# Attention with a relative-position band: the order of the key tiles, and the width of the band's last transposed piece

**Trace summary.** One profiled execution on the slowest core, in us unless ns is written; L12 is line 12 of the kernel. 1 busy time (PEld: TensorE's weight loads), 2 busy tenths in 40 slices (PEclk: granted clock), 3 DMA queues, 4 the chain that ended last, 5 costly groups with the idle time before them and its releaser, 6 DMA issues. The chain is left out here.

```text
span 2498.2 us, 40581 instructions
## 1 busy us (share of the span) xinstructions
PE 1884.3 (75%) x12452; PEld 1086.7 (43%) x12453; DVE 1748.9 (70%) x2390; ACT 1260.0 (50%) x2426; POOL 1075.7 (43%) x1388
## 2 busy tenths in 40 slices
PE   3788888874209999213799898999988888666995
PEld 2466666674105555112333333333333333444774
DVE  3377777785709999456988888988888886442443
ACT  2688888872102222010466666666666666411442
POOL 2388888891453333553333233323322221236442
PEclk8789898985659999656899999999999999768998
DMA  6232233225011111115455445545554441201124
GB/s 195 70 98 94 93 91 92 94 89 179 29 43 34 35 35 36 44 39 185 144 169 167 147 147 161 158 137 159 159 159 134 136 132 54 70 24 54 55 58 130
DMA packets 262890, 257.86 MB, mean 103 GB/s; under 512 B 22809, under 2 KB 213082, under 8 KB 262458
## 3 DMA queue, kind: packets, MB, share of 16 engines
q1 hardware_dynamic: 243962, 233.68, 30.6%
q0 software_dynamic: 8384, 17.25, 2.2%
q10 hardware_dynamic: 10368, 4.72, 0.7%
HBM read 151.69 MB, written 103.90 MB: 102 GB/s over the span
## 5 line engine op out<-in xcount | busy, mean ns | idle before, releaser
L2149 ACT ACTIVATE at_prob<-at_T 128x512 f32<-128x512 f32 x1024 | 555.5, 595 | 315.6 <-PE at_T L2063 224.5
L2211 DVE TENSOR_REDUCE at_part<-at_S 128x2 f32<-128x1024 f32 x512 | 616.3, 1221 | 11.0
L374 POOL TENSOR_TENSOR all_XN<-mb_h,mb_Crep 128x1024 f32<-128x1024 f32 x128 | 301.3, 2366 | 73.9 <-DVE mb_h L571 67.7
L2135 PE MATMUL at_AC<-at_prob,a_Vg 128*32 128x512 f32 x2048 | 272.7, 604 | 0.3 <-ACT at_prob L2149 0.2
L2063 PE MATMUL at_T<-all_ident,a_slab 128*128 128x128 f32 x1408 | 224.7, 286 | 0.0
L2209 DVE TENSOR_TENSOR at_S<-at_S,a_slab 128x400 f32<-128x400 f32 (+4 forms) x320 | 153.0, 478 | 82.7 <-PE at_S L2037 63.8
L2063 PEld LDWEIGHTS at_T<-all_ident,a_slab 128*128 128x128 f32 x1408 | 148.8, 141 | 79.9 <-issue 79.9
L1176 POOL TENSOR_TENSOR e_hid<-e_t,e_sl 128x512 f32<-128x512 f32 x72 | 91.1, 1265 | 191.3 <-ACT e_sl L1149 191.3
L467 ACT ACTIVATE mb_ub<-mb_uT,mb_BT 128x256 f32<-128x256 f32 x352 | 149.2, 496 | 38.6 <-DVE mb_uT L535 38.6
L1951 POOL TENSOR_TENSOR a_slab<-a_slab,at_qe 128x32 f32<-128x32 f32 x128 | 31.4, 246 | 314.3 <-DMA a_slab<-skew 309.8
L696 PE MATMUL mb_Y<-all_ident,all_XN 128*128 128x128 f32 x1024 | 146.4, 296 | 26.4 <-POOL all_XN L374 26.1
(11 more groups left out here) (284 smaller groups left out, 3937.7 us busy)
## 6 DMA issues: line engine op xcount, KB each, us to landing
skew<-at_qe SPq DMA_DIRECT2D x128, 400.0 KB, 3.1
a_slab<-skew SPq DMA_DIRECT2D x128, 400.0 KB, 3.6
mb_Crep<-mamba_bc SPq DMA_DIRECT2D x128, 256.0 KB, 3.1
mb_Brep<-mamba_bc SPq DMA_DIRECT2D x40, 256.0 KB, 3.6
a_Q<-qk_parts SPq DMA_DIRECT2D x64, 96.0 KB
a_KL<-qk_parts SPq DMA_DIRECT2D x64, 96.0 KB
a_KR<-qk_parts SPq DMA_DIRECT2D x64, 96.0 KB
qk_parts<-at_parts SPq DMA_DIRECT2D x24, 256.0 KB
```

What stands on the lines that cost most here:

```text
L374: pool.tensor_tensor(hc[:, t % NK, :, :], h[:, t % NH, :, :], Crep[:, t % NC:t % NC + 1, :].broadcast_to([P, C, W]), ALU.mult).then_inc(s[ ...
L2135: last = pe.matmul(AC[STRIP * h:STRIP * (h + 1), :], Vg[:, x // 2 % 2, kt, h, :], prob[:, (32 * x + 4 * p + h) % NPROB, :], start=(p == 0) ...
L2149: nc.scalar.activation(prob[:, g % NPROB, :], T[:, m % 3, :], ACT.Exp).then_inc(s["t_done"], 1)
L2211: dve.tensor_reduce(part[:, q % 2, half, h:h + 2], S[:, n % 2, :, :], AX, ALU.max, negate=True).then_inc(s["s_done"], 1)
```

**Timings so far.**

- time, median of 3 runs: 2503.79 us (2499.03 to 2503.91)
- profiled execution: 2499.89 us, span 2498.2 us
- busy over the span: PE 75%, DVE 70%, ACT 50%, POOL 43%
- mean granted TensorE clock: 0.883 of full speed
- attention stage: about 1195 to 2145 us of the span
- copies of the accumulators, one a block (L2154): 32, first at 1241.2 us, last at 2141.7 us

**Task.**

```python
def _L1_attn_ref(hidden_states, Wq, bq, Wk, bk, Wv, bv, Wo, bo, dist_emb):
    HIDDEN, NUM_HEADS, HEAD, LEFT, RIGHT = 128, 16, 8, 64, 8
    ...
    attn = jnp.einsum('bhld,bhrd->bhlr', q, k) * scale
    dist = jnp.arange(L)[None, :] - jnp.arange(L)[:, None]
    dist = jnp.clip(dist, -LEFT, RIGHT) + LEFT
    pos_emb = dist_emb[dist]
    rel = jnp.einsum('bhld,lrd->bhlr', q, pos_emb) * scale
    attn = jax.nn.softmax(attn + rel, axis=-1)
    out = jnp.einsum('bhlr,bhrd->bhld', attn, v)
    out = out.transpose(0, 2, 1, 3).reshape(B, L, H)
    return out @ Wo.T + bo
...
x = L0_attn_x                                    # (4, 1024, 128)
x = x + _L0_attn_ref(_layernorm(x, axis=-1), ...)   # Mamba
x = x + _L0_ffn_ref(_layernorm(x, axis=-1), ...)    # mixture of experts
x = x + _L1_attn_ref(_layernorm(x, axis=-1), L1_attn_Wq, ..., L1_attn_dist_emb)
x = x + _L1_ffn_ref(_layernorm(x, axis=-1), ...)    # mixture of experts
return x
```

**Modification.** Key tiles are visited in another order. Before, the five tiles that touch a band came first in each block and the three without a band last; now tiles with a band and without one come in turn, as far as the numbers allow. Which steps get a band is now asked of `banded`, and `last_banded`, which says when a slab's buffer may be loaded again, is worked out from the new order. Beside that, the d = 2 piece is transposed as 8 key columns (the other 120 hold zeros) in place of 128: the weights are 128 x 8 and the output has 8 partitions, while the moving identity stays 128 x 128. In a block, 44 transposes are made, of which 16 (first half of the sequence) or 12 (second half) are of d = 2.

```diff
--- before.py
+++ after.py
@@ -1883,12 +1883,18 @@
     span = range(beats.FIRST, beats.last)
 
     def tile_order(x):
-        return (0, 1, 2, 3, 4, 5, 6, 7) if x % 2 == 0 else (3, 4, 5, 6, 7, 0, 1, 2)
+
+        return (0, 1, 5, 2, 6, 3, 7, 4) if x % 2 == 0 else (3, 4, 5, 0, 6, 1, 7, 2)
+
+    def banded(x, step):
+
+        near = [(qt, tile_order(x)[step // 4] - (x % 2 * LT + qt) + 1) for qt in range(LT)]
+        return [(qt, d) for qt, d in near if 0 <= d <= 2]
 
     def last_banded(n):
 
         x, qt = n // 4, n % 4
-        return ("T", x, 4 * min(qt + 1 + x % 2, 4) + 3)
+        return ("T", x, max(step for step in range(32) if qt in dict(banded(x, step))))
 
     with Room(nc, "at") as room:
         sb, sem = room.sb, room.sem
@@ -2055,13 +2061,11 @@
                     return both
 
                 def add_band(x, step):
-                    kt = tile_order(x)[step // 4]
-                    for qt in range(LT):
-                        d = kt - (x % 2 * LT + qt) + 1
-                        if 0 <= d <= 2:
-                            at = slab[:, (4 * x + qt) % NSLAB, step % 4, d * P:(d + 1) * P]
-                            last = pe.matmul(T[:, t_place["T", x, step] % 3, qt * P:(qt + 1) * P], at, ident[:, :],
-                                             is_transpose=True, start=False, stop=True, skip_group_check=True)
+                    for qt, d in banded(x, step):
+                        keys = RIGHT if d == 2 else P
+                        at = slab[:, (4 * x + qt) % NSLAB, step % 4, d * P:d * P + keys]
+                        last = pe.matmul(T[0:keys, t_place["T", x, step] % 3, qt * P:(qt + 1) * P], at, ident[:, :],
+                                         is_transpose=True, start=False, stop=True, skip_group_check=True)
                     return last
 
                 for t in span:
@@ -2100,7 +2104,7 @@
                             pe.wait_ge(s["t_done"], m - 1)
                         both = turned(x, step)
                         for k in range(2):
-                            if step < 20:
+                            if banded(x, step):
                                 add_band(x, step + k).then_inc(s["t_ok"], 1)
                             else:
                                 both[k].then_inc(s["t_ok"], 1)
```

**Effect.** New time over old: 0.9956, so close to no change.

The changed kernel takes 2492.2 us (2488.3 to 2492.83, 5 runs) against 2502.8 us for the kernel before: a ratio of 0.9956, 95% interval 0.9942 to 0.9971. It is 0.44% faster, 11 us, where 42 us were forecast. The time lies 0.2 us above the range given (2428 to 2492).

The account below looks back on a forecast made before the run. In the attention stage neither TensorE nor VectorE was taken as the limit throughout; each waits for the other in turn. The order's 32 us and the narrow pieces' 10 us summed to 42 us off: 2462 us, range 2428 to 2492.

Parts of the forecast that it names:

- TensorE and VectorE wait for each other in turn: Attention stage: TensorE busy 90%, VectorE 86%, neither the limit throughout; VectorE lost 63.8 us to score matmuls, TensorE about 72 to VectorE.
- half of this wait, 32 us: Attention stage: alternating heavy and light tiles gives back about half of VectorE's wait for scores, 1.0 us a block, 32 us.
- The narrow pieces, counted as 10 us: TensorE's transposes: 448 of 1,408 get weight loads 34 ns shorter (141 towards 107), 15 us of work, 10 counted.
- The way to the other side: Slabs released later, so reload and GpSimd fix reach VectorE late: 32 tiles waiting 1.5 us more, 48 us, 2552 us; given little.
- five beats of reserve: Slab reload in the attention stage: five beats remain, 9 us against about 4 us needed, so late slabs were given little.

**Why the prediction was wrong.**

**The main cause.** The change has two parts. The narrow transposes make nearly all of the gain: alone they took 8.6 us off (ratio 0.9965, 0.9955 to 0.9976). The new order alone took some 3 us off (0.9988, 0.9977 to 1.0), because what it gives back it loses again on VectorE: of 18.8 us of waits for scores regained, 11.4 us went into the minimum `at_least` and 7.2 us into the wait ahead of `at_Qm`. With the order, slabs are released later, GpSimd waits longer for their transfers (440.7 us in the changed kernel in place of 309.8), and its long operations of 1.04 to 2.13 us, which follow that wait, then meet `at_least`, an operation of VectorE on 128 x 4 elements that has two SBUF inputs and lasts until GpSimd is done. With those GpSimd operations moved ahead of the wait, and nothing else, the changed kernel took 0.9917 of the kernel before in place of 0.9956 (2478.28 us), while the minima fell from 37.6 to 20.9 us. With 11 slab buffers in place of 8, so that the slabs come early, it took 2474.21 us (0.9897), and the minima 21.0 us.

**That TensorE and VectorE wait for each other in turn: right.** VectorE was busy 86.0% and TensorE 90.9% before, 88.5 and 90.3% after in the same 100 us, and VectorE's wait for scores did fall with the order alone, 63.8 to 45.0 us.

**That half of this wait, 32 us, would come back and be time saved: wrong, in two ways.** This is the step that failed. First, a term was left out, the collision above, which cost 13.4 us over 31 blocks (891.7 to 878.3 us when it alone was taken away). Second, the term was too large even without it, and the half rested on no row: with GpSimd taking the maxima ahead of its correction of the slab, and the narrow pieces, in both orders, the new one is 12 to 13 us faster than the old (2474.56 and 2487.73 us, ratios to the kernel before of 0.9898 and 0.9946). VectorE's wait for scores was still 42.0 us, against 59.2 in the old order, 17.2 us less, and 3.8 us of that came up again ahead of `at_Qm` (4.5 to 8.3 us). What is left, 13.4 us, is what the stage gained (13.1 us). Summed over 24 blocks from the timeline, the waits at beats 14 and 15 fell from 22.5 to 3.9 us in the changed kernel, but those ahead of beat 12 (12.5 to 11.8) and beat 0 (11.0 to 10.8) and behind the result's transposes (25.0 to 24.3) stayed. In the second half's blocks the tile ahead of beat 12 is key tile 5 in both orders, with three bands, and the one ahead of beat 0 is now key tile 6, with three bands too. Yet moving these tiles away too, with 11 slab buffers, brought 2474.21 only to 2471.52 us: the waits came back at other beats, 43.2 us in all. What sets this remainder, which of TensorE's works or their gaps, wasn't separated and stays open.

**The narrow pieces, counted as 10 us: right in size, with a wrong term.** The prediction let each of 448 loads fall by 34 ns, towards that of 32 columns, and counted 10 of the 15 us without a reason. The load fell by 57 ns (142 to 85). 448 x 57 ns is 25.5 us of loads, of which 12.1 us show in the transposes' busy time and 8.6 us in the run time. That 10 and 8.6 lie close is in part luck: the load fell by more, and a smaller share of it counted. The Trainium skill, "TensorE: Matmul & The Clock Gate", section "LDWEIGHTS (loading the stationary operand)", has the time proportional to the number of columns; the trace agrees that fewer columns are faster, but 8 columns in place of 128 take 85 ns in place of 142, not a sixteenth, and the measurement decides.

**The way to the other side: the right event, the wrong place.** The prediction named the later release of the slabs, but looked for its cost only where VectorE reads a slab, found five beats of reserve there, and gave it little. There it cost nothing: VectorE's band additions wait for GpSimd's correction of the slab (the fix) 18.9 us before and 19.2 us after. That figure was also misread as a recurring wait. It is a single one, at the first slab, before the 1195 us at which the prediction lets the stage begin:

```profile
1173.95 0.45 DVE L2209 TENSOR_TENSOR at_S<-at_S,a_slab 128x272 f32<-128x272 f32 x1 [18.88 <-POOL a_slab L1951]
```

And the prediction counted too few slabs: by `last_banded`, six of the eight query tiles of a pair of blocks are released later, by two, four and six beats in the first half's block and by two, four and four in the second's, where it named two tiles. The five beats of reserve hold even so; the cost came through what stands behind the fix in GpSimd's order.

**What to carry to other kernels.**

When a change delays a transfer, follow the engine that waits for it in program order: what it does next moves too, and may land on another engine's work. Ask of every long GpSimd operation which VectorE operations it will meet; beside a maximum that reads PSUM it cost nothing here, beside a tiny operation with two SBUF inputs up to 1.65 us each time. And the waits of two engines that wait for each other in turn didn't come back in full here when the work was evened out: price that by what remains at each beat, and by where a wait may come up again, not by a share of the total.

**What the runs showed of the hardware.**

A blocked VectorE operation isn't idle in the trace but busy: the 128 x 4 minimum lasts 161 ns, and 0.2 to 1.81 us in the changed kernel when it meets a GpSimd operation, with no wait and no releaser shown. The sign is its end, 0.01 to 0.02 us after the end of GpSimd's operation, and a mean (294 ns) far from the median (164 ns). Of the 1.22 us maxima, which read PSUM, some 40 ran beside a GpSimd operation of 1.04 us or more in the same trace, and none took longer than 1.23 us.

A float32 weight load of 8 columns took 85 ns, of 32 columns 107, of 128 columns 141.
